# Gated attention and mixture of experts on one core: which work the last scatters and gathers wait for, and where the page table's words are loaded

## The chip, the cores and the metric

The kernel runs on one core of a Trainium2 chip. The metric is the device time of one execution in microseconds. Three runs of the kernel before took 591.7, 589.6 and 589.28 us; their median is 589.6 us. Each engine has its own queue of instructions: TensorE (PE, its weight loads PEld), VectorE (DVE), ScalarE (ACT), GpSimd (POOL) and SyncE (SP). Semaphores order them.

## The reference, cut to what matters

`x` has 8 batches of 512 rows with 256 columns; it is normalized by row. One branch is an attention over the columns, the other a shared expert plus a mixture of 32 experts of which each row takes six:

```
xn = layernorm(x)
q, k, v = xn @ Wq, xn @ Wk, xn @ Wv                        # per batch, 512 x 256
a = softmax((q.T @ k) / sqrt(8))                           # 256 x 256
s = (a @ v.T).T @ Wo
scores = softmax(xn @ gate.T)                              # 4096 x 32
keep the 3 best of 8 groups of 4, then the 6 best experts; weights divided by their sum
y = sum over e of combine[:, e] * ((silu(xn @ w1[e].T) * (xn @ w3[e].T)) @ w2[e].T)
shared = (silu(xn @ sw1.T) * (xn @ sw3.T)) @ sw2.T
out = x + s * silu(y + shared)
```

## The kernel before, in words

**First phase, by batch.** For each batch of 512 rows (four tiles of 128) TensorE computes the attention with the help of the 256 x 256 product of the normalized rows with themselves, and the shared expert. The products of a batch have semaphores: `s_s_ps` for the scores, `s_y_ps` for the shared expert's two halves, `s_r_ps` and `s_m_ps` for two products of 256 x 256, `s_at_ps` for the two halves of the attention's output. DVE picks each row's six experts and gives each of the 24,576 pairs of row and expert a place in a buffer in memory, `slots_d`, which is cut into 224 pages of 128 rows. A page belongs to one expert. GpSimd writes the rows there with 24 scatters a batch (an indirect DMA of 128 rows each, line 487), 192 in all. Before some of them it waits for a product of TensorE (`let_pass`, lines 463 to 474).

**Second phase, the expert loop.** The 224 pages are done as 112 pairs. The loop is not a loop in the program: `in_steps` (line 86) writes out steps, and in each step a stage handles the pair that is its lead ahead. For TensorE a step is: turn pair s's hidden rows (`turn_hidden`, line 845), the output product of pair s - 2 (`expert_out`, line 857), turn the rows of pair s + 5 (`turn_rows`, line 818), and the two up products of pair s + 3 (`hidden`, line 835). Odd pairs up to 23 are turned by DMA (`DMA_TRANSPOSE`, line 403), so `turn_rows` has nothing to do for them; all others are turned by TensorE. SP loads the slots of each pair (lines 403 and 407). The first 14 pairs may be loaded when seven batches are scattered, as far as DVE has found them full; from pair 14 on SP waits for all scatters (line 393). ACT copies, DVE splits, ACT evicts the output of a pair, and SP stores it back over the pair's slots (line 412).

**The page table.** Which expert a page has is known only at run time. DVE computes it, TensorE turns the column into a row, and DVE copies it as 38 words (six pages a word, five bits each) to one partition (`table_row`, line 1034). TensorE's sequencer needs the words in registers, because an expert's weights are found by an address made from them (`weights_at`, lines 799 to 802): shifts, masks and sums in registers stand between the matmuls of line 835 and line 857. In the kernel before, two loads of 19 words each (lines 795 to 797, by `registers`, whose load has line 68) stand ahead of the whole expert loop.

**Third phase, overlapped.** GpSimd fetches the results with 192 gathers (line 508): 32 tiles of rows, six each. A gather waits for the store of the pairs in which its rows can be, for a free place in a ring of 16, and for TensorE's turned rows (`s_eT_ps`) or turned hidden rows (`s_ehT_ps`) of a later pair. DVE adds the six results of a tile with their weights (line 1133), ACT applies silu (line 662), DVE multiplies with the attention's output and adds x (lines 1141, 1146), and SP stores the tile.

**Where the words lie.** `w_packed` is a place in the large buffer `early`. The ring of the gathers, `gath`, is at the beginning of the same buffer.

Of the kernel before, what the change touches and what calls it, by code (L numbers as in the profile page):

```python
# [12 lines left out]
I32 = mybir.dt.int32  # L13
# [7 lines left out]
TB = S // P  # L21
# [64 lines left out]
def in_steps(*stages):  # L86

    for s in range(min(-lead for _, lead, _ in stages), max(n - lead for _, lead, n in stages)):
        for stage, lead, n in stages:
            if 0 <= s + lead < n:  # L90
                stage(s + lead)


def gated_attention_moe(nc, x, wq, wk_, wvT, wo, gwT, wexp, sw13T, sw2T, out):
    with ExitStack() as ctx:
# [71 lines left out]
        xT = [v.rearrange("p (c n) -> p c n", c=2 * HC) for v in x_halves]  # L167

        gath = early[:, 0:GATH_RING * H].rearrange("p (k c) -> p k c", k=GATH_RING)
        at = raw_at[0] + HALF * WEXP  # L170
        w_packed = early[0:1, at:at + WORDS]
        assert at + WORDS <= GATH_RING * H <= (1 + XN_RING) * TB * H + HC * S
        at = (1 + XN_RING) * TB * H + HC * S
        y_e = early[:, at:at + RING * H].rearrange("p (k c) -> p k c", k=DEEP)
        at += RING * H
        x_l, ysh_l, g_l, o_l = ([early[:, at + (2 * n + k) * H:at + (2 * n + k + 1) * H] for k in range(2)] for n in range(4))
        assert at + 8 * H <= places["at"] + HALF * WEXP
        w16 = w_all[:].bitcast(F16)

        full, gfull = TB * E, TB * GROUPS  # L180
# [263 lines left out]
        def _(pool):  # L444
# [18 lines left out]
            def let_pass(b, n):  # L463

                nxt = b + 1 < B
                due = {4: (s_y_ps, 2 * b + 1), 7: (s_r_ps, b + 1), 9: (s_y_ps, 2 * b + 2),
                       11: (s_m_ps, b + 1), 15: (s_at_ps, 2 * b + 2)}
                if nxt:
                    due.update({2: (s_lg_ps, b + 2), 13: (s_cnt, b + 2), 17: (s_ab_ps, HC * b + HC + 1),
                                19: (s_a_ps, b + 2), 21: (s_xt_ps, 2 * b + 6) if b + 2 < B else (s_a_ps, b + 2)})  # L470
                else:
                    due[2] = (s_s_ps, b + 1)
                if n in due:
                    pool.wait_ge(*due[n])

# [19 lines left out]
            for at in range(GATHERS):  # L495
                pages = at + E
                complete = min(-(-pages // 2), PAIRS)
                for pair in range(stored, complete):
                    pool.wait_ge(s_store[pair % DEEP], 16 * (pair // DEEP + 1))
                stored = complete  # L500
                if at >= GATH_RING:
                    pool.wait_ge(s_acc, at - GATH_RING + 1)
                ahead = at // 2 + 18 + SOON
                if at % 2 == 0:
                    pool.wait_ge(s_ehT_ps, min(ahead, PAIRS))
                else:
                    pool.wait_ge(s_eT_ps, turns(min(ahead + SOON + 1, PAIRS - 1)))
                pool.indirect_dma_start(gath[:, at % GATH_RING, :], None, slots_d[:, :],  # L508
                                        bass.IndirectOffsetOnAxis(ap=slot_at[:, rank_of(at):rank_of(at) + 1], axis=0)
                                        ).then_inc(s_gath[at % GATH_RING], 16)  # L510
# [162 lines left out]
        def _(pe):  # L673
# [111 lines left out]
            for b in range(B):  # L785
# [3 lines left out]
            pe.wait_ge(s_ident16, 1)  # L789
            pe.wait_ge(s_table, 1)  # L790
            pe.transpose(ps[0:1, 5, 0:P], table[:], ident[:]).then_inc(s_table_ps, 1)
            pe.wait_ge(s_tables, 1)
            pe.wait_ge(s_y, 2 * B)

            half = WORDS // 2
            packed = [word for at in (0, half)
                      for word in registers(nc, ENG.PE, w_packed.bitcast(I32), at, half, 0, (1 << 31) - 1)]

            def weights_at(tile):

# [47 lines left out]
            def expert_out(p):  # L848
# [9 lines left out]
                                       w16[:, bass.ds(at + (w_low * WEXP + HC * 2 * I), H)],  # L858
                                       start=(n == 0), stop=(n == 2))
                mm.then_inc(s_ey_ps, 1)  # L860
            in_steps((turn_hidden, 0, PAIRS), (expert_out, -LATE, PAIRS), (turn_rows, SOON + 2, PAIRS), (hidden, SOON, PAIRS))


        @block.vector
# [336 lines left out]
```

## Time and profile before

| | us |
|---|---|
| median of three runs | 589.6 |
| the profiled execution | 589.88 |
| its span, first to last instruction | 588.1 |
| TensorE busy | 518.2 (88%) |
| DVE busy | 469.7 (80%) |
| GpSimd busy | 388.6 (66%) |
| ACT busy | 370.5 (63%) |

The mean granted clock of TensorE is 0.944 of full speed. The chain of work that ended last is 50% TensorE, 19% GpSimd, 16% DVE, 10% "issue" (time in which an engine waited for nothing that the profile shows) and 4% DMA. A row of the section below names an engine, a line of the program, the operation and its tiles (out<-in). Times are microseconds from the start of the span. The last group's rows have minimum, median and maximum of a duration in ns, then the first and the last start; PEldq is TensorE's sequencer, which reads the queue ahead of the array.

### The profile page before, as it was taken

The page shows a single profiled execution, that of the slowest core. Times are in us where ns is not written, and L with a number is a line of the kernel's source. Part 1 is how long each engine was busy: PE and PEld are TensorE (multiplying, and loading weights), DVE is VectorE, ACT ScalarE, POOL GpSimd, SP SyncE. Part 2 cuts the span into 40 slices and gives each one's busy share as a digit, 9 for nine tenths or more (in the row PEclk, how much of TensorE's full clock was granted, in tenths as well). Part 3 has the DMA queues.
Part 4 walks back from the last instruction along what each step waited for, and adds up shares of the span by engine and source line. Part 5 has one row for each costly group of instructions (what it writes and reads, how often), then busy time and mean ns, then how long its engine had stood idle before and what let it go on. Part 6 is the DMA issues. An engine that isn't in the chain of part 4 may idle for free.

```text
span 588.1 us, 14473 instructions
## 1 busy us (share of the span) xinstructions
PE 518.2 (88%) x4095; PEld 441.8 (75%) x4095; DVE 469.7 (80%) x1443; ACT 370.5 (63%) x606; POOL 388.6 (66%) x402
## 2 busy tenths in 40 slices
PE   7779898989889799856999999999999999999920
PEld 6457676767677677545999999999999999999910
DVE  6996989888997889890544468888888888888984
ACT  5645756584847574633565777777777777777720
POOL 1047777777777777787400577777777767777773
PEclk9969999998999899996999999999999999999965
DMA  8999999988888453466999899999999999999893
GB/s 302 419 374 348 382 349 365 329 281 290 301 268 286 143 206 135 153 232 183 235 223 251 279 337 342 337 370 352 347 344 364 347 341 357 350 354 350 279 292 94
DMA packets 111288, 174.80 MB, mean 297 GB/s; under 512 B 25072, under 2 KB 68848, under 8 KB 110320
## 3 DMA queue, kind: packets, MB, share of 16 engines
q1 hardware_dynamic: 87280, 108.29, 54.9%
q0 software_dynamic: 18432, 50.36, 26.2%
q10 hardware_dynamic: 5504, 15.24, 7.1%
q8 instruction: 40, 0.66, 0.4%
q14 instruction: 32, 0.26, 0.1%
HBM read 78.41 MB, written 92.27 MB: 290 GB/s over the span
## 4 chain that ended last, share of the span: by engine, by line
PE 50%; POOL 19%; DVE 16%; issue 10%; DMA 4%; ACT 1%; DVEq 0%; ACTq 0%; POOLq 0%
PE ps L835 24%; POOL slots_d L487 18%; PE ps L857 11%; PE ps L818 7%; PE ps L845 4%; DMA slots_d<-work,slot_at 2%; DMA early<-slots_d,slot_at 1%; PE ps L710 1%; PE ps L732 1%; DVE w_all L1050 1%; DVE sw L1133 1%; DVE stats L877 1%; POOL early L508 1%; DMA s_all<-in_x 1%; DVE gains L1023 1%
## 5 line engine op out<-in xcount | busy, mean ns | idle before, releaser
L508 POOL DMA_INDIRECT early<-slots_d,slot_at x192 | 192.1, 1001 | 100.5 <-DMA slots_d<-early 39.0
L487 POOL DMA_INDIRECT slots_d<-early,slot_at x96 | 96.8, 1009 | 61.0 <-issue 26.8
L487 POOL DMA_INDIRECT slots_d<-work,slot_at x96 | 97.4, 1015 | 29.3 <-issue 28.7
L835 PE MATMUL ps<-w_all,xnT 128*128 x798 | 99.3, 275 | 0.4 <-ACT xnT L647 0.4
L668 ACT ACTIVATE early<-ps 128x512 f32<-128x512 f32 x112 | 66.7, 597 | 45.2 <-PE ps L857 43.7
L1133 DVE SCALAR_TENSOR_TENSOR sw<-early,wk,sw 128x256 f32<-128x256 f32 x160 | 77.7, 486 | 7.6 <-DMA early<-slots_d,slot_at 4.2
L835 PEld LDWEIGHTS ps<-w_all,xnT 128*128 128x128 f16 x798 | 75.8, 99 | 8.7 <-issue 0.7
L647 ACT ACTIVATE xnT<-ps 128x1024 f16<-128x1024 f16 x67 | 68.1, 1018 | 11.0 <-PE ps L818 11.0
L818 PE MATMUL ps<-ident,work 128*128 128x128 f16 x796 | 61.4, 221 | 9.6 <-issue 9.6
L653 ACT ACTIVATE work<-ps 128x256 f32<-128x256 f32 x112 | 43.1, 385 | 35.1 <-PE ps L835 35.1
L818 PEld LDWEIGHTS ps<-ident,work 128*128 128x128 f16 x796 | 53.4, 99 | 12.0 <-issue 9.8
L857 PE MATMUL ps<-w_all,work 128*128 x447 | 61.4, 274 | 0.0
L1159 DVE CAST work<-ps 128x256 f16<-128x256 f32 x75 | 31.6, 422 | 35.7 <-PE ps L845 33.6
L1152 DVE SCALAR_TENSOR_TENSOR work<-ps,work 128x256 f32<-128x256 f32 x112 | 46.4, 414 | 13.0 <-ACT work L653 12.9
L710 PE MATMUL ps<-early,work 128*128 128x256 f32 x128 | 36.0, 431 | 17.5 <-ACT work L533 17.5
L835 PE MATMUL ps<-w_all,sw 128*128 x396 | 48.6, 273 | 0.0
L857 PEld LDWEIGHTS ps<-w_all,work 128*128 128x128 f16 x447 | 43.6, 98 | 4.8 <-issue 0.5
L710 PEld LDWEIGHTS ps<-early,work 128*128 128x128 f32 x128 | 26.0, 209 | 25.4 <-ACT work L533 21.0
L718 PE MATMUL ps<-xnT,sw 128*128 128x512 f16 x192 | 44.0, 379 | 0.0
L845 PE MATMUL ps<-ident,work 128*128 128x128 f32 x223 | 42.7, 273 | 1.1 <-DVE work L1152 1.1
L835 PEld LDWEIGHTS ps<-w_all,sw 128*128 128x128 f16 x396 | 37.4, 98 | 3.8
L726 PE MATMUL ps<-early,work 128*128 128x256 f32 x128 | 36.4, 435 | 1.2 <-DVE work L1044 1.2
(164 smaller groups left out, 960.9 us busy)
## 6 DMA issues: line engine op xcount, KB each, us to landing
slots_d<-early SPq DMA_DIRECT2D x112, 256.0 KB
work<-slots_d SPq DMA_DIRECT2D x100, 256.0 KB
slots_d<-pad SPq DMA_DIRECT2D x7, 3072.0 KB, 27.5
w_all<-in_wexp ACTq DMA_DIRECT2D x7, 1536.0 KB
slots_d<-work SPq DMA_DIRECT2D x1, 5120.0 KB, 19.8
s_all<-in_x SPq DMA_DIRECT2D x8, 512.0 KB, 10.1
ysh_d<-work ACTq DMA_DIRECT2D x8, 512.0 KB, 8.3
early<-ysh_d SPq DMA_DIRECT2D x32, 128.0 KB
```

The costliest lines, as they stand in the source:

```text
L487: pool.indirect_dma_start(slots_d[:, :], bass.IndirectOffsetOnAxis(ap=slot_at[:, at:at + 1], axis=0), split[b % XN_RING][:, t, :], None).t ...
L508: pool.indirect_dma_start(gath[:, at % GATH_RING, :], None, slots_d[:, :], bass.IndirectOffsetOnAxis(ap=slot_at[:, rank_of(at):rank_of(at) ...
L647: act.activation(x_halves[n % 3], turned_pair(p), ACT.Copy).then_inc(s_eT, 1)
L668: act.activation(y_e[:, p % DEEP, :], ps[:, 2 + p % 2, :], ACT.Copy, scale=1.0 / W_UP).then_inc(s_ey, 1)
L710: mm = pe.matmul(ps[:, bank, m * H:(m + 1) * H], lhs[:, k, m * P:(m + 1) * P], rhs[:, k, :], start=(k == 0), stop=(k == HC - 1))
L718: mm = pe.matmul(ps[:, 4 + 2 * m + w, :], sw13[:, w_low, w, k, m * P:(m + 1) * P], xnT16[:, x_low, k, :], start=(n == 0 and k == 0), stop= ...
L818: mm = pe.transpose(turned_pair(p)[:, at:at + P], slot16[:, at_slot(p) + h, low, c * P:(c + 1) * P], ident16[:])
L835: mm = pe.matmul(ps[:, 5 + p % 2, h * 2 * I:(h + 1) * 2 * I], turned_x(p)[:, x_low * HC + k, h * P:(h + 1) * P], w16[:, bass.ds(at + (w_lo ...
L845: mm = pe.transpose(turned_hidden(p)[:, h * P:(h + 1) * P], h_e[p % 2][:, h, :], ident[:])
L857: mm = pe.matmul(ps[:, 2 + p % 2, h * H:(h + 1) * H], hT_e[p % 3][:, h_low, h, :], w16[:, bass.ds(at + (w_low * WEXP + HC * 2 * I), H)], s ...
L1133: dve.scalar_tensor_tensor(acc[:, k, :], gath[:, at % GATH_RING, :], wk[:, rank_of(at):rank_of(at) + 1], ysh_l[k] if at % TOP_K == 0 else ...
L1152: dve.scalar_tensor_tensor(h_e[p % 2], up(p)[:, :, 1, :], 1.0 / (X_UP * W_UP), silu_e[p % 2], ALU.mult, ALU.mult).then_inc(s_eh, 1)
```

## The change: what it does, and the diff

- **Scatters of the last batch.** The waits that GpSimd has before scatters 2, 4, 7, 9, 11 and 15 of the last batch go. It waits before scatter 0 for `s_r_ps`, before 1 for the second half of the shared expert, before 2 for `s_m_ps`, before 5 and 7 for the two halves of the attention's output.
- **The last 12 gathers.** From gather 180 on the wait on turned rows or turned hidden rows is replaced by one on `s_ey_ps`, the finished output products: 110 for gather 180, 111 for 181, 112 (all) from 182 on.
- **The words.** The two loads of 19 words are gone. A fourth stage of the loop, `load_word`, stands between `turn_rows` and `hidden`, one pair further ahead than `hidden`; for every third pair it loads one word. Before the first it waits for DVE's copy (`s_tables`), which TensorE no longer does ahead of the loop. `w_packed` moves to another place in `early`, outside the ring of the gathers.

```diff
-        at = raw_at[0] + HALF * WEXP
+        at = raw_at[1] + HALF * WEXP
         w_packed = early[0:1, at:at + WORDS]
-        assert at + WORDS <= GATH_RING * H <= (1 + XN_RING) * TB * H + HC * S
+        assert GATH_RING * H <= (1 + XN_RING) * TB * H + HC * S
...
-        assert at + 8 * H <= places["at"] + HALF * WEXP
+        assert at + 8 * H <= raw_at[1] + HALF * WEXP
...
                 else:
-                    due[2] = (s_s_ps, b + 1)
+                    due = {0: (s_r_ps, B), 1: (s_y_ps, 2 * B), 2: (s_m_ps, B), 5: (s_at_ps, 2 * B - 1), 7: (s_at_ps, 2 * B)}
...
-                if at % 2 == 0:
+                if at >= GATHERS - 2 * TOP_K:
+                    pool.wait_ge(s_ey_ps, min(at - GATHERS + 2 * TOP_K + PAIRS - 2, PAIRS))
+                elif at % 2 == 0:
                     pool.wait_ge(s_ehT_ps, min(ahead, PAIRS))
...
-            pe.wait_ge(s_tables, 1)
             pe.wait_ge(s_y, 2 * B)
 
-            half = WORDS // 2
-            packed = [word for at in (0, half)
-                      for word in registers(nc, ENG.PE, w_packed.bitcast(I32), at, half, 0, (1 << 31) - 1)]
+            packed = []
+
+            def load_word(p):
+                if p == 0:
+                    pe.wait_ge(s_tables, 1)
+                if 2 * p % FIELDS == 0:
+                    packed.extend(registers(nc, ENG.PE, w_packed.bitcast(I32), 2 * p // FIELDS, 1, 0, (1 << 31) - 1))
...
-            in_steps((turn_hidden, 0, PAIRS), (expert_out, -LATE, PAIRS), (turn_rows, SOON + 2, PAIRS), (hidden, SOON, PAIRS))
+            in_steps((turn_hidden, 0, PAIRS), (expert_out, -LATE, PAIRS), (turn_rows, SOON + 2, PAIRS),
+                     (load_word, SOON + 1, PAIRS), (hidden, SOON, PAIRS))
```

## Rows read from the trace of the kernel before

**Rows 1.** Busy time by stretch: stretch, its length, busy time by engine, PEclk, DMA share, GB/s.

```profile
350.00:400.00 50.00, 50.00 (x537) 46.13 (x534) 43.15 (x108) 37.89 (x63) 38.07 (x39) 1.00 1.01 346
```

**Rows 2.** TensorE in order of time, early expert loop: start, length, what.

```profile
285.42 1.47 PE L835 MATMUL ps<-w_all,xnT 128*128 x12
287.61 1.47 PE L835 MATMUL ps<-w_all,work 128*128 x12
```

**Rows 3.** The chain that ended last, head of the expert loop: start, length, what.

```profile
261.89 7.90 issue
269.79 1.03 PE ps L818 x8
...
272.10 4.71 PE ps L835 x24
```

**Rows 4.** TensorE and GpSimd in order of time, last products and gather 180.

```profile
560.80 0.83 PE L857 MATMUL ps<-w_all,work 128*128 x6
...
564.17 0.82 PE L857 MATMUL ps<-w_all,work 128*128 x3
...
564.77 0.99 POOL L508 DMA_INDIRECT early<-slots_d,slot_at  x1 [0.30 <-DVE sw L1133]
```

**Rows 5.** The chain that ended last, at the last gather.

```profile
579.08 2.92 DMA early<-slots_d,slot_at
```

**Rows 6.** Line 68, the loads of registers.

```profile
L68 PEldq TENSOR_LOAD <-early x2: 2317/3877/5437, 261.9 to 264.3; - x2
L68 SPq TENSOR_LOAD <-ready_at x1: 1597/1597/1597, 257.2 to 257.2; - x1
```

**Rows 7.** TensorE's last products and two of the last batch's scatters.

```profile
252.44 1.89 PE L710 MATMUL ps<-work,early 128*128 128x256 f32 x8
...
255.76 3.72 PE L726 MATMUL ps<-work,early 128*128 128x256 f32 x16 [1.44 <-ACT work L610]
...
257.85 0.96 POOL L487 DMA_INDIRECT slots_d<-work,slot_at  x1 [0.30 <-issue]
...
286.57 0.96 POOL L487 DMA_INDIRECT slots_d<-work,slot_at  x1 [0.30 <-issue]
```

**Rows 8.** SP's queue in order of time: first loads of slots.

```profile
259.04 0.33 SPq L407 DMA_DIRECT2D work<-slots_d  x1
...
262.36 0.44 SPq L407 DMA_DIRECT2D work<-slots_d  x1
...
266.28 2.56 SPq L403 DMA_TRANSPOSE work<-slots_d  x2
```

**Rows 9.** DMA issues: count, KB each, median us from issue to landing.

```profile
early<-in_wexp SPq DMA_DIRECT2D x2, 768.0 KB, 5.5
```

**Rows 10.** DVE in order of time: its last work ahead of the expert loop.

```profile
261.81 2.08 DVE L1050 SCALAR_TENSOR_TENSOR w_all<-early,w_all 128x256 f16<-128x256 f32 x6
```

**Rows 11.** Busy time by stretch, as rows 1: where TensorE's clock changes.

```profile
262.00:263.00 1.00, 0.00 (x0) 0.00 (x0) 1.00 (x4) 0.00 (x0) 1.00 (x1) 0.70 0.87 215
...
276.00:277.00 1.00, 1.00 (x14) 0.91 (x13) 0.00 (x0) 0.15 (x1) 0.69 (x2) 0.97 0.34 123
```

**Rows 12.** Lines 835 and 828, TensorE's sequencer and array, in five stretches.

```profile
L835 PEldq ALU_OP  x3: 32/36/36, 454.0 to 454.8; - x3
L835 PEld LDWEIGHTS ps<-w_all,xnT x2: 97/98/98, 455.4 to 455.4; 128*128 128x128 f16 x2
...
L835 PEldq ALU_OP  x5: 32/36/36, 284.9 to 287.3; - x5
L835 PEld LDWEIGHTS ps<-w_all,xnT x12: 97/98/98, 285.4 to 286.5; 128*128 128x128 f16 x12
...
L828 PEldq EVENT_SEMAPHORE  x17: 51/51/51, 284.8 to 322.7; - x17
...
L828 PEldq EVENT_SEMAPHORE  x3: 51/51/51, 320.3 to 325.1; - x3
...
L828 PEldq EVENT_SEMAPHORE  x72: 51/51/51, 351.3 to 538.1; - x72
```

## The prediction

> **What bounds the kernel now.** I read four things in this order: busy times by stretch, TensorE's order in time and the chain of waits at the start of the expert loop, the queues of SP and TensorE's sequencer there, and the end. In the loop TensorE is busy 50.00 of 50 us at full clock [rows 1]; a step takes 2.19 us without turned rows [rows 2] and 2.63 with them (72 waits of line 828 from 351.3 to 538.1 [rows 12]). Up to pair 24 the two alternate, 2.41 on average. So from 272 us to 565 us the time is TensorE's. Two stretches are not. In the head of the loop the chain shows 7.90 us of "issue" from 261.89 (DVE has just copied the page table), then the first turned rows at 269.79 and the first expert products at 272.10 [rows 3]. In the tail GpSimd issues the last gathers some 1.3 us apart, the last at 579.08, and a transfer follows [rows 4, 5].
>
> The 7.90 us are the 38 words of the page table: two loads of 19 registers on TensorE's queue, 2317 and 5437 ns, from 261.9 and 264.3 [rows 6]. TensorE does nothing else meanwhile.
>
> **The scatters' waits.** Five waits on earlier scatters replace six on later ones. The last batch's scatters are 1.27 us apart, number 2 at 257.85, so number 0 at 255.3, 5 at 261.7 or later, 7 later still. The products that they would wait for are done: m, before which r and y stand in TensorE's order, starts at 252.44 and ends by 254.4, 3.5 us before scatter 2 and ahead of scatter 0 too; the attention halves end by 257.7 and 259.5 (255.76 + 3.72) [rows 7], 4 us before scatters 5 and 7. What stands behind a waiting scatter is the rest of them, up to 286.57, and behind these SP's load of pair 14. No wait holds, and none that goes did: cost 0, at most one scatter's 1.3 us either way.
>
> **The gathers' waits.** Gather 180 starts at 564.77, the others follow. It will want expert product 110, which starts at 560.80 and takes 0.83; the last product of all ends at 564.17 + 0.82 = 565.0, before gather 181 [rows 4]. Cost 0. The gathers before are tied to TensorE, so if TensorE comes earlier they come earlier by as much, and the tail keeps its length. The bound of a loss is that of the slack between the last product and gather 182, 2.3 us; no gain is possible, since GpSimd's issue sets the pace.
>
> **The words: the head.** The first turned rows no longer stand behind a word. They need pair 0's slots, which SP issues at 259.04 [rows 8]. When such a 256 KB load lands isn't printed; the nearest rows are 2.92 us for a gather of 128 KB, from start to the end of its transfer [rows 5], and 5.5 for the 768 KB weight loads [rows 9]. I take 3.0, near the row of like size. Pair 0's rows turn at 262. Next in TensorE's queue come one word, pair 2's rows, and then pair 0's products. Pair 2's slots are issued at 262.36 [rows 8], land at 265.4, and turning takes 1.03 at the lower clock [rows 3]; the first products start at 266.45 instead of 272.10: **-5.65 us**. A landing after 5.5 us leaves -3.15. DVE's last low weights (261.81 + 2.08 [rows 10]) don't bind; SP issues the other four of the first six pairs without TensorE, by 266.28 + 2.56 = 268.84 [rows 8], and these are used from 269 on at one each 2 us.
>
> **The clock.** The granted clock is half (0.50, 1.2 GHz) from some point in 262 to 263 and back at 2.4 GHz at the start of 276 to 277 [rows 11], 6.2 us after the work resumed. With the same 6.2 us after 265.4 it is back at 271.6: 5.2 us of half clock behind the first products instead of 3.9, 1.3 us more, half of it lost: **+0.6**; 0 if it comes back as far behind the products as before, +1.3 at twice that.
>
> **The words in the loop.** Every third pair now has a load just ahead of its products, on TensorE's sequencer, which runs ahead of the array; behind it stand the address arithmetic and the 24 instructions of that pair. A load costs what the lead doesn't cover. The lead in the dense part is 1.4 us (register instructions of a pair's products from 454.0, its first weights at 455.4); in the early part 0.5 (284.9 and 285.4), of which the arithmetic itself takes some 0.4 [rows 12]. The sequencer's wait of line 828 comes 17 times from 284.8 to 322.7, 2.37 us apart, against the array's 2.41: it gains 0.04 a step, and has gained about 0.46 when the dense part begins. From 320.3 to 325.1 it makes a step in 2.4 [rows 12]; the dense array needs 2.63, so there it has 0.2 a step, 0.6 over three.
>
> The price of one load: 14 registers took 1597 ns, 19 took 2317 and 5437 [rows 6]; 0.11, 0.12 and 0.29 us each. From both sides: at least 0.12, at most the 1.6 us of the smallest load, if that were all a fixed cost; but five registers more cost 0.72 more. I take TensorE's mean, 7.75/38 = 0.20, and 0.05 for one more instruction: 0.25. Of the seven loads of pairs 3 to 21 the first falls in the half clock, where the array is slow and hides it: 6 x 0.25 - 0.46 = **+1.1**; +0.6 at 0.17 a load, +1.6 at 0.34. Of the 30 from pair 24 on each is under the 0.6 of room: **0**; without that cover they would cost 7.5.
>
> **Pair 14.** SP loads it when all scatters have landed: 286.57 + 2.9 = 289.5 by the gather's row [rows 5, 7], and its own landing at 292.5 or later (5.5: 295). Its rows are turned five steps of 2.41 after 287.61, at about 299.5 [rows 2]; 4 us earlier is 295.4. Cost 0, but it caps the gain: at 6.9, or 4.4 at the late end.
>
> **Sum.** -5.65 + 0.6 + 1.1 = -3.95. The profiled execution took 589.88 (span 588.1 and 1.8 around it): 585.9. The median of the three runs is 0.3 below it: **585.7 us**.
>
> **Rivals.**
> *A, the loads are hidden everywhere.* For it: TensorE has no gap in the early part. Against: the 0.5 us of lead. -5.65 + 0.6 = -5.05: 584.5.
> *B, a load of one word has a fixed cost*, the case on the other side. A load of c costs 7c - 0.46 early and, over 0.6, 30(c - 0.6) - 1.0 in the dense part (1.0 is the spare lead, spent once). That eats the head's 5.05 at 37c = 24.5, c = 0.66. From there the kernel is slower: at c = 1.0 by 12.5, 602; at 1.6 by 34.7. For it: no load of one register stands in the trace, and a stall of a saturated TensorE is paid in full. Against: three loads whose time goes with their registers.
> *C, c between 0.45 and 0.66:* the early part pays, the dense part hardly: at 0.55, 3.4 back, -1.7: 587.9; at 0.66, 589.6.
> *D, the head doesn't shrink as it says:* the slots land late (5.5) and the first products gain 3.15; less 1.7, -1.4: 588.2.
> The Trainium skill (DMA: Bandwidth & Descriptors, "Latency and other measured facts") gives a tensor load into registers a floor of about 600 ns; the skill's Runtime: NRT & Kernel Launch ("Instruction fetch mechanics") gives about 200 ns a register even in bulk. The trace agrees with the second and cannot show the first. By the first page the estimate is 0.6 to 0.65 a load and C's upper end, by the second my forecast.
>
> **Chances.** Forecast 0.62 with a range of its own of 584.9 to 587.2; A 0.15, B 0.08, C 0.09, D 0.06. Within 0.5%, 2.95 us, a measurement of this kernel can't be told from no change: faster is under 586.65. Of the forecast some 0.50 lies there, with A and a little of C and D 0.67; B makes slower 0.08; the rest is same, 0.25. The range holds all but B and A's far edge: 584.0 to 589.6.
>
> **What would show it.** 38 one-word loads on TensorE's queue of 0.2 to 0.3 us; first turned rows near 262, first expert products near 266.5; full clock from 271 or 272; between 275 and 325 about 1 us of gaps of TensorE ahead of some pairs' products, and none in the dense part; the last scatter at the same 286 to 287; the last gather 4 us earlier. Loads over 0.6, or dense steps over 2.63, mean B. A first product after 268 means D. No gaps and 584 to 584.7 mean A.

## The result: 592.9 us, a little slower

In 21 runs of each kernel on the same chips the changed kernel took 592.9 us (median; 590.04 to 595.42) and the kernel before 589.51 (587.3 to 593.96). The ratio is 1.005 with a 95% interval of 1.0032 to 1.0069. The profiled execution took 593.56, its span 591.8. So the change costs some 3 us where 4 were forecast to be won.

Two lines of the page of the changed kernel: the engines (busy time, share, instructions), and the chain that ended last, by engine.

```profile
PE 523.2 (88%) x4095; PEld 435.0 (74%) x4095; DVE 469.6 (79%) x1443; ACT 370.2 (63%) x606; POOL 381.9 (65%) x402
...
PE 56%; DVE 16%; POOL 14%; issue 8%; DMA 3%; ACT 1%; SPq 1%; DVEq 0%; ACTq 0%; POOLq 0%
```

The share of TensorE is as before, its busy time 5 us longer. The page says nothing more; the loop has to be cut into stretches. Line 835 of before is 840 here, 818 is 823, 857 is 862, 828 is 833, 508 is 510.

**The head.** The chain that ended last, changed kernel, 257 to 271 us (start, length, what):

```profile
257.03 1.58 SPq L68
...
259.34 1.32 SPq L403
...
262.14 2.99 DMA work<-slots_d
...
265.18 1.03 PE ps L823 x8
266.22 4.50 PE ps L840 x24
```

The 7.90 us of "issue" [rows 3] are gone. In their place stand SP's own load of 14 registers, its issues of the transposes, and the slots of pair 2, which land 2.99 us after their issue. The first products start at 266.22 on the chain, 5.9 us before the 272.10 of [rows 3].

**Four marks.** The products of pairs 2, 23 and 110, and the last gather. TensorE in order of time, kernel before (start, length, what; the last gather of before is in [rows 5]):

```profile
277.09 1.47 PE L835 MATMUL ps<-w_all,xnT 128*128 x12
...
326.56 1.47 PE L835 MATMUL ps<-w_all,work 128*128 x12
...
554.70 1.47 PE L835 MATMUL ps<-w_all,sw 128*128 x12
```

TensorE and GpSimd in order of time, changed kernel (in brackets the idle time before a row, and what ended it):

```profile
271.74 1.61 PE L840 MATMUL ps<-w_all,xnT 128*128 x12 [0.18 <-DVE work L1158]
...
324.39 1.52 PE L840 MATMUL ps<-w_all,work 128*128 x12 [0.64 <-DVE work L1158]
...
560.25 1.59 PE L840 MATMUL ps<-w_all,sw 128*128 x12 [0.58 <-issue]
...
569.99 0.95 POOL L510 DMA_INDIRECT early<-slots_d,slot_at  x1 [0.87 <-PE ps L862]
...
582.89 0.95 POOL L510 DMA_INDIRECT early<-slots_d,slot_at  x1 [0.30 <-issue]
```

Start and length added, the changed kernel stands at 273.35, 325.91 and 561.84 against 278.56, 328.03 and 556.17. That is 5.2 us ahead, then 2.1 ahead, then 5.7 behind, and 3.8 behind at the last gather:

| stretch | forecast | measured |
|---|---|---|
| head and clock, to pair 2's products | -5.05 | -5.2 |
| early part, to pair 23's | +1.1 | +3.1 |
| dense part, to pair 110's | 0 | +7.8 |
| tail, to the last gather | 0 | -1.9 |
| sum | -3.95 | +3.8 |

**The dense part.** The sequencer's wait ahead of the products and the loads of words, changed kernel (minimum, median, maximum in ns; first and last start in us; the first row is of the whole execution, the others are of single stretches):

```profile
L68 PEldq TENSOR_LOAD <-early x38: 297/726/1154, 261.8 to 559.0; - x38
...
L68 PEldq TENSOR_LOAD <-early x29: 391/791/1079, 331.2 to 559.0; - x29
...
L833 PEldq EVENT_SEMAPHORE  x70: 51/51/51, 351.1 to 537.8; - x70
...
L68 PEldq TENSOR_LOAD <-early x1: 1072/1072/1072, 356.0 to 356.0; - x1
```

TensorE in order of time around the load at 356.0, changed kernel:

```profile
354.00 0.61 PE L823 MATMUL ps<-ident,work 128*128 128x128 f16 x8
354.45 1.47 PE L840 MATMUL ps<-w_all,xnT 128*128 x12
...
356.63 0.61 PE L823 MATMUL ps<-ident,work 128*128 128x128 f16 x8
357.63 1.52 PE L840 MATMUL ps<-w_all,sw 128*128 x12 [0.38 <-DVE work L1158]
```

DVE in order of time, and the sequencer's wait ahead of these last products:

```profile
354.63 0.41 DVE L1158 SCALAR_TENSOR_TENSOR work<-ps,work 128x256 f32<-128x256 f32 x1
...
357.05 0.41 DVE L1158 SCALAR_TENSOR_TENSOR work<-ps,work 128x256 f32<-128x256 f32 x1
```

```profile
L833 PEldq EVENT_SEMAPHORE  x1: 51/51/51, 357.2 to 357.2; - x1
```

A load of one word takes 0.73 us in the median, not 0.25; in the dense part 0.79. From 351 to 538 the steps are (537.8 - 351.1)/69 = 2.71 us, where [rows 12] give (538.1 - 351.3)/71 = 2.63. The rows around 356 show one: the products of a pair come 3.18 us after those before. DVE is named as the releaser of the 0.38, but its work of line 1158 that these products need, that on the pair two before, had ended at 355.04 (354.63 + 0.41). The sequencer's wait for it stands right behind the load and is over at 357.2, before DVE's next work of that line ends (357.05 + 0.41). What ended the wait is the sequencer, coming out of a load that ran from 356.0 to 357.1. The windows say the same (columns as in [rows 1]; the first two are for the clock at the head, the last for the dense part):

```profile
269.00:270.00 1.00, 1.00 (x7) 0.74 (x6) 0.42 (x1) 0.20 (x1) 0.70 (x2) 0.54 0.62 22
270.00:271.00 1.00, 0.76 (x8) 0.47 (x6) 0.00 (x0) 0.26 (x1) 0.84 (x1) 1.00 0.30 73
...
350.00:400.00 50.00, 49.59 (x518) 44.31 (x517) 41.66 (x104) 36.46 (x62) 36.83 (x38) 1.00 0.99 337
```

The last row has 518 matmuls where [rows 1] have 537, although TensorE still reads 49.59 of 50 us busy. Part of each gap doesn't show: a row's time runs to its modelled end (0.61 for the turned rows at 356.63, though the next products can start 0.45 after them, as those at 354.45 do behind turned rows at 354.00), so 0.55 of delay reads as a gap of 0.38, and the twelve matmuls behind it take 1.52 for 1.47. A busy share of 99% hides a loss of 3%; counts and step lengths don't.

### The profile page after: what moved, and what is told of

Same layout as the page of the kernel before. It is cut to its first block, busy times and chain, and to the rows that moved or that the text cites. A ratio compares the mean times of both kernels' runs of the same rounds, so it can differ in the third digit from the quotient of the medians.

```text
span 591.8 us, 14510 instructions
## 1 busy us (share of the span) xinstructions
PE 523.2 (88%) x4095; PEld 435.0 (74%) x4095; DVE 469.6 (79%) x1443; ACT 370.2 (63%) x606; POOL 381.9 (65%) x402
## 4 chain that ended last, share of the span: by engine, by line
PE 56%; DVE 16%; POOL 14%; issue 8%; DMA 3%; ACT 1%; SPq 1%; DVEq 0%; ACTq 0%; POOLq 0%
PE ps L840 26%; POOL slots_d L487 14%; PE ps L862 11%; PE ps L823 7%; PE ps L850 4%; PE ps L712 2%; PE ps L728 2%; PE ps L720 2%; DVE sw L1139 2%; DVE stats L883 1%; PE ps L734 1%; DMA slots_d<-work,slot_at 1%; DVE xnT L935 1%; DMA s_all<-in_x 1%; DVE w_all L1056 1%
## 5 line engine op out<-in xcount | busy, mean ns | idle before, releaser
L510 POOL DMA_INDIRECT early<-slots_d,slot_at x192 | 186.6, 972 | 110.0 <-issue 42.9
L840 PE MATMUL ps<-w_all,sw 128*128 x396 | 51.1, 274 | 2.1 <-issue 0.8
L712 PE MATMUL ps<-early,work 128*128 128x256 f32 x128 | 35.8, 429 | 18.1 <-ACT work L535 18.1
L840 PEld LDWEIGHTS ps<-w_all,sw 128*128 128x128 f16 x396 | 33.2, 97 | 14.8 <-issue 8.6
L728 PE MATMUL ps<-work,early 128*128 128x256 f32 x128 | 31.4, 401 | 6.7 <-ACT work L612 6.7
```

Of the source, the lines that this page charges most:

```text
L712: mm = pe.matmul(ps[:, bank, m * H:(m + 1) * H], lhs[:, k, m * P:(m + 1) * P], rhs[:, k, :], start=(k == 0), stop=(k == HC - 1))
L840: mm = pe.matmul(ps[:, 5 + p % 2, h * 2 * I:(h + 1) * 2 * I], turned_x(p)[:, x_low * HC + k, h * P:(h + 1) * P], w16[:, bass.ds(at + (w_lo ...
```

## The experiments

The expectations name theories by a letter; each is told in words beside it. Medians are of runs on the same chip as those of the kernel before, and a ratio has its 95% interval.

**Which part loses: words alone.** The changed kernel with the waits of the kernel before.

```diff
-                    due = {0: (s_r_ps, B), 1: (s_y_ps, 2 * B), 2: (s_m_ps, B), 5: (s_at_ps, 2 * B - 1), 7: (s_at_ps, 2 * B)}
+                    due[2] = (s_s_ps, b + 1)
-                if at >= GATHERS - 2 * TOP_K:
-                    pool.wait_ge(s_ey_ps, min(at - GATHERS + 2 * TOP_K + PAIRS - 2, PAIRS))
-                elif at % 2 == 0:
+                if at % 2 == 0:
```

> The words are loaded one by one along the loop and w_packed lies in its new place, but the scatters and gathers wait as in the kernel before. Theory B (one load of a word costs a fixed 0.7 to 0.8 us on TensorE's sequencer, 37 of them take back more than the head gains): all of the change's 3 us are here, so 592.5 to 593 against 589.5 before. Rival W (the new waits of scatters and gathers cost time): 1 to 3 us less than the whole change, 590 to 591.5.

593.76 against 589.95, 1.007 (1.0049 to 1.0092). The dense part (from pair 23's products to pair 110's; 556.17 - 328.03 = 228.14 before) is 7.7 us longer, and the kernel's 38 loads have a median of 696 ns.

**Waits alone.** The kernel before with the new waits of GpSimd only (the diff above the other way round).

> Only the waits of the last batch's scatters and the last 12 gathers are changed; the 38 words are loaded in two loads of 19 ahead of the loop as before. Theory B: no change, 589.5 +- 0.6, since every new wait is met when it is reached. Rival W: slower by 1 to 3 us.

590.41 against 589.95, 1.0008 (0.9993 to 1.0023). Early and dense part are as long as before (49.5 and 228.14). The head stands 1.3 us later in this execution (first products at 273.36), but so does the sixth batch's last scatter (223.79 for 222.43), which lies ahead of every wait that was changed. So the whole loss is in the words; the waits are worth nothing that can be measured.

**Each word twice.** A second load of the same word, into a register that nothing reads.

```diff
-                    packed.extend(registers(nc, ENG.PE, w_packed.bitcast(I32), 2 * p // FIELDS, 1, 0, (1 << 31) - 1))
+                    at = 2 * p // FIELDS
+                    packed.extend(registers(nc, ENG.PE, w_packed.bitcast(I32), at, 1, 0, (1 << 31) - 1))
+                    registers(nc, ENG.PE, w_packed.bitcast(I32), at, 1, 0, (1 << 31) - 1)
```

> The changed kernel with every word loaded twice, the second load into a register that nothing reads. Theory B: 38 more loads of 0.73 + 0.06 us; one load a time already uses up the slack of three steps (0.6 us), so nearly all of it shows: 37 x 0.8 = 29 us more than the change, 620 to 624. Rival A (the sequencer hides loads, the loss is elsewhere, for instance in the address arithmetic that needs a fresh word): under 5 us more, 593 to 598.

592.59, 1.0036 (1.0009 to 1.0062), as the changed kernel. The trace has 38 loads, not 76: the second load isn't in the program that ran. Whether it fell out as unread or as a repeat of the first, the trace doesn't tell. This run says nothing on the price of a load. The next ones change how many loads there are, with every word used.

**19 words at the head, then four at a time.** Words 0 to 18 ahead of pair 1's rows, where TensorE waits for pair 2's slots anyway; from pair 57 on, four words at a time.

```diff
-                if 2 * p % FIELDS == 0:
-                    packed.extend(registers(nc, ENG.PE, w_packed.bitcast(I32), 2 * p // FIELDS, 1, 0, (1 << 31) - 1))
+                if 2 * p % FIELDS == 0 and len(packed) == 2 * p // FIELDS:
+                    at = len(packed)
+                    n = 19 if at == 0 else 4
+                    packed.extend(registers(nc, ENG.PE, w_packed.bitcast(I32), at, min(n, WORDS - at), 0, (1 << 31) - 1))
```

> The changed kernel, but 19 words come in one load at pair 0, while TensorE waits for pair 2's slots anyway, and the other 19 in five loads of up to four words from pair 57 on. Theory F (a load has a fixed part of some 0.6 us in the loop and some 0.1 us a register): a load of four takes 1.0 to 1.2 us, TensorE's lead of 1.4 us covers it but for 0.2 us, the head's 5.9 us stay: 584 to 585.5. Rival G (each register is a round trip of 0.7 us under traffic): a load of four takes 2.9 us, 1.9 us lost at each of five, 593.

588.06, 0.9965 (0.9947 to 0.9984); the dense part 5.35 longer than before, with five loads.

**19 at the head, then single words every fourth pair.** The same with one word at pairs 24, 28, 32 and so on, long before it is needed.

```diff
-                if 2 * p % FIELDS == 0:
-                    packed.extend(registers(nc, ENG.PE, w_packed.bitcast(I32), 2 * p // FIELDS, 1, 0, (1 << 31) - 1))
+                if p == 0 or p >= DMA_PAIRS and (p - DMA_PAIRS) % 4 == 0 and len(packed) < WORDS:
+                    packed.extend(registers(nc, ENG.PE, w_packed.bitcast(I32), len(packed), 19 if p == 0 else 1, 0, (1 << 31) - 1))
```

> The changed kernel with 19 words in one load at pair 0 (under the wait for pair 2's slots) and the other 19 one by one, every fourth pair from pair 24 on, each well ahead of its use. A single load took 0.73 us (median) in the change and the sequencer regains 0.18 us a step in the dense part. Theory P (a load is free as long as the lead of 1.4 us is regained before the next): 4 steps give 0.72 back, so next to nothing is lost, the head's 5.9 us stay: 583.5 to 585.5. Rival Q (TensorE loses most of every load, however far apart they are): 19 x 0.6 = 11 us lost, 593 to 596.

585.74, 0.9916 (0.9886 to 0.9947). The dense part has the length of before to the hundredth, 228.14.

**19 at the head, then single words every third pair from 57.** n = 19 at the first load, 1 at the others.

> As the paced kernel, but the last 19 words come one by one every third pair from pair 57 on, just where the changed kernel has them. Theory P: three steps give 0.54 back of 0.79, so 0.25 is lost at each of 19 loads, less the lead of 1.0 once: 3.7 us more than the paced kernel, 587.5 to 589. Rival Q: the same as the paced kernel.

588.76, 0.9972 (0.995 to 0.9994); the dense part 5.5 longer than before. Line 68 in these three kernels, in their order:

```profile
L68 PEldq TENSOR_LOAD <-early x6: 1551/2015/2610, 262.2 to 539.5; - x6
```

```profile
L68 PEldq TENSOR_LOAD <-early x20: 297/378/2222, 261.8 to 510.8; - x20
```

```profile
L68 PEldq TENSOR_LOAD <-early x20: 309/853/2284, 262.3 to 554.0; - x20
```

Two things stand out. The 19 words of the head took 2.2 to 2.3 us each time, as the first of the two loads in [rows 6]; the second one there took 5.4 for as many. And a load of four words (the last of three) took 1.55 to 2.6 us. The theory that I formed on this (R) was that every word costs a read of its own, and that a load has no fixed part.

**The gathers' traffic.** Of the 192 gathers only the first 16 are made, and the sums use what stands in their ring: the kernel leaves out the fetching of the other results. It asks whether the gathers' transfers make a load long.

```diff
-                pool.indirect_dma_start(gath[:, at % GATH_RING, :], None, slots_d[:, :],
+                if at < GATH_RING:
+                    pool.indirect_dma_start(gath[:, at % GATH_RING, :], None, slots_d[:, :],
...
-                    dve.wait_ge(s_gath[at % GATH_RING], 16 * (at // GATH_RING) + 16)
+                    dve.wait_ge(s_gath[at % GATH_RING], 16)
```

> The changed kernel with the first 16 gathers only; the other 176 are left out (DVE sums what the ring holds). Theory T (the loads are slow because of the gathers' traffic): from 325 us on a load takes 0.3 us as in the quiet stretch before, and the dense part goes at 2.63 us a step. Rival U (what slows a load is the rest, SP's loads and stores of slots): loads stay at 0.6 to 0.9 us from 325 us on and the loop is as long as in the change.

One run, 581.95 (less work, so the total isn't compared). The loads of the dense part:

```profile
L68 PEldq TENSOR_LOAD <-early x29: 372/543/937, 330.1 to 551.8; - x29
```

543 ns for 791 (818, 802 and 849 in three more kernels with all gathers and a load every third pair): the gathers are a part of a load's time, not the whole. The dense part is 1.4 us over that of before instead of 7.8.

**A load at every pair.** 112 loads, each used by its own pair.

```diff
-                if 2 * p % FIELDS == 0:
-                    packed.extend(registers(nc, ENG.PE, w_packed.bitcast(I32), 2 * p // FIELDS, 1, 0, (1 << 31) - 1))
+                word = registers(nc, ENG.PE, w_packed.bitcast(I32), 2 * p // FIELDS, 1, 0, (1 << 31) - 1)[0]
+                packed.append(word)
...
-                word, n = packed[tile // FIELDS], tile % FIELDS
+                word, n = packed[tile // 2], tile % FIELDS
```

> The changed kernel with a load of the pair's word ahead of every pair's products, 112 loads instead of 38, each used. Theory B: a step of the sequencer is 2.45 + 0.79 = 3.24 us against 2.63 of the array in the dense part (88 pairs, 0.6 each) and 0.4 to 0.8 each in the early part: 55 to 65 us more than before's loop, less the head's 5.9: 635 to 655. Rival A (loads are hidden): under 600.

One run, 619.9. Line 68 and the sequencer's wait:

```profile
L68 PEldq TENSOR_LOAD <-early x112: 296/342/1092, 263.4 to 585.8; - x112
...
L833 PEldq EVENT_SEMAPHORE  x64: 51/51/51, 352.9 to 538.9; - x64
```

Slower than all others, but shorter than I had expected, since the loads are: 49.9 us in all, 0.45 each. A step takes (538.9 - 352.9)/63 = 2.95 us. Here the sequencer is always the later one, so a step without a load would take it 2.95 - 0.45 - 0.05 = 2.45 (the 0.05 is the prediction's estimate for one more instruction). The array's is 2.63. The difference is what the sequencer can gain in a step: 0.18, the value that the expectations before this run had used too.

**Two words per load, every sixth pair.** n = 2.

> The changed kernel with two words a load, every sixth pair. Theory R (in the loop a load takes about 0.33 + 0.42 us a register, from 0.75 for one and 2.0 for four): 1.2 us a load. Three loads in the early part cost 3.3, the 15 in the dense part exceed the spare lead of 1.0 and the slack of 1.1 by 0.2 each, 3.4; with the head's -5.9, 2.2 that the early part loses without any load, and 0.8 regained in the tail: +2.2, 592. Theory F (0.6 fixed, 0.1 a register): 0.8 us, hidden in the dense part: 588.

587.91, 0.9968 (0.9944 to 0.9992). The 19 loads took 538 to 1569 ns, 868 in the median, and the dense part is 2.1 longer.

**Four words per load, every twelfth pair.** n = 4, from word 0, so at words 0, 4, 8 and on.

> The changed kernel with four words a load, every twelfth pair. Theory R: 2.0 us a load; the slack of twelve steps (2.2 us) would regain it, but the lead holds 1.0 at once, so 1.0 is lost at each of 8 loads of the dense part and 1.8 at the one in the early part: +4.8 in all, 594. Theory F: 587. Theory S (only the rate counts: what is regained between two loads, not how long one is): 589 to 590.

585.56, 0.994 (0.9923 to 0.9957).

```profile
L68 PEldq TENSOR_LOAD <-early x10: 328/363/955, 264.1 to 541.8; - x10
```

Four words in 363 ns, half of what one word took in the changed kernel. This refutes my theory of one read a word. But the loads of four words at words 19, 23 and on had taken 1.55 to 2.6. What differs is where they start.

**Eight words at the head, then single ones every third pair from 24.** n = 8 at the first load, 1 at the others.

> The changed kernel with eight words in one load at pair 0 and single words from pair 24 on as in the change: no load between the second and the 24th pair. Theory B: the seven loads of the early part are worth 1.7 us, so 1.7 under the change, 591; its dense part as long as the change's, 235.9 us against 228.1 before. Rival: the early part's 4 us of loss are not the loads' at all, and the time stays at 592.9.

590.2, 1.0013 (0.9994 to 1.0033). The early part has the 49.5 us of before, with the first products as early as in the changed kernel (266.07). So what the early part of the changed kernel loses is lost to its loads. The dense part is 5.1 us longer, with 29 loads, but not evenly: up to pair 64 it has lost nothing (6.5 us ahead of before at both ends), and all of it goes after that. Line 68 from 325 to 415 us and from 415 to 560:

```profile
L68 PEldq TENSOR_LOAD <-early x12: 297/346/577, 326.4 to 413.2; - x12
```

```profile
L68 PEldq TENSOR_LOAD <-early x17: 414/802/1206, 421.1 to 551.9; - x17
```

The same loads at the same distance take 0.35 us first and 0.80 later. Up to 421 us, while the lead is whole or nearly so, a load starts 1.1 to 1.3 us after the start of the products ahead of it; from 437 on it starts 1.4 to 1.7 us after them.

**Four words per load, shifted by one.** The first load takes word 0 alone, the others four from words 1, 5, 9 and on. Against the kernel of fours the loads are shifted by one word in four, and by it they stand at pairs 3, 15, 27 and on instead of 12, 24, 36.

```diff
-                    n = 4
+                    n = 1 if at == 0 else 4
```

> As the kernel with four words a load, but the first load takes one word, so that the others start at words 1, 5, 9 and so on instead of at multiples of four. Theory L (up to four words that start at a multiple of four are one read of about 0.3 us; any other word is a read of its own): loads of 1.2 to 2.5 us instead of 0.3 to 0.9, each 0.5 to 1 us over TensorE's lead, so 3 to 8 us slower than e10_four: 589 to 594. Rival M (what matters is the moment at which a load falls, not its address): as e10_four, 585 to 586.

591.73, 1.003 (1.0007 to 1.0053), the dense part 8.5 longer.

```profile
L68 PEldq TENSOR_LOAD <-early x11: 305/1807/2757, 261.8 to 558.2; - x11
```

**The kernel before with 20 and 18 words for 19 and 19.** The second load now starts at word 20.

```diff
-            half = WORDS // 2
-            packed = [word for at in (0, half)
-                      for word in registers(nc, ENG.PE, w_packed.bitcast(I32), at, half, 0, (1 << 31) - 1)]
+            packed = [word for at, n in ((0, 20), (20, WORDS - 20))
+                      for word in registers(nc, ENG.PE, w_packed.bitcast(I32), at, n, 0, (1 << 31) - 1)]
```

> The kernel before with its words loaded as 20 and 18 instead of 19 and 19, nothing else. Theory L: 5 reads and 4 + 2 reads of 0.3 us, 3.3 us in place of 7.75, so the expert loop starts 4.4 us earlier (but no earlier than pair 2's slots land and turn): 585 to 586. Rival M: 7.8 us as before, 589.5.

585.95 against 590.1, 0.994 (0.9919 to 0.996).

```profile
L68 PEldq TENSOR_LOAD <-early x2: 1603/1727/1851, 262.9 to 264.8; - x2
```

The chain of this kernel at the head:

```profile
262.84 3.60 issue
266.44 1.03 PE ps L817 x8
...
268.75 3.35 PE ps L834 x22
```

The same 38 words in 3.45 us instead of 7.75, and "issue" at 3.60 instead of 7.90 [rows 3]. Two numbers changed in the kernel before bring what the whole change was forecast to bring.

**All words at the head, behind the first turned rows.** The changed kernel with loads of 20 and 18 at pair 0, and none in the loop.

```diff
-                if 2 * p % FIELDS == 0:
-                    packed.extend(registers(nc, ENG.PE, w_packed.bitcast(I32), 2 * p // FIELDS, 1, 0, (1 << 31) - 1))
+                if p == 0:
+                    for at, n in ((0, 20), (20, WORDS - 20)):
+                        packed.extend(registers(nc, ENG.PE, w_packed.bitcast(I32), at, n, 0, (1 << 31) - 1))
```

> The changed kernel with all 38 words loaded at pair 0, as 20 and 18, under the wait for pair 2's slots, and no load in the loop. Theory L: 3.3 us from 262.0, done by 265.4 when pair 2's slots land; TensorE starts its products 5.6 to 5.9 us earlier than before, loses 1 to 2 in the early part to pair 14's wait for the scatters, and has the 228.1 us dense part of before: 584.5 to 585.5. Rival M: 7.8 us of loads, 588 to 589.

585.37, 0.9933 (0.9907 to 0.9959): the lowest median of all, but by the ratios within the error that of the kernel before with 20 and 18 words (0.994), of the one with a load every fourth pair (0.9916) and of aligned fours (0.994). TensorE in order of time:

```profile
261.80 0.50 PE L824 MATMUL ps<-ident,work 128*128 128x128 f16 x6
265.66 1.01 PE L824 MATMUL ps<-ident,work 128*128 128x128 f16 x8 [3.36 <-DMA work<-slots_d]
266.46 2.77 PE L841 MATMUL ps<-w_all,xnT 128*128 x12
```

The two loads lie from 262.2 to 265.6, inside the wait for pair 2's slots. The first products start 5.6 us earlier than before and the dense part is 228.14 again. Since `w_packed` has its new place here and the loads take 1766 and 1611 ns, against 1851 and 1603 in the old one, its place isn't what made the words dear. Of the gain 1.2 us go back at pair 14, whose rows TensorE waits for. The chain of the kernel with a load every fourth pair shows how:

```profile
285.19 6.12 DMA slots_d<-work,slot_at
...
291.37 2.81 DMA work<-slots_d
...
294.31 0.61 PE ps L823 x8
```

GpSimd issues the last scatters at 285 to 287, the last has landed at 291.3, and only then may SP load pair 14.

**Two more early pairs.** The same with 16 pairs that may be loaded before the last batch is scattered.

```diff
-EARLY = 14
+EARLY = 16
```

> As e14_head38, but 16 pairs instead of 14 may be loaded before the last batch's scatters have landed, if DVE found them full. Theory C (in all kernels with a short head TensorE waits about 1 us for pair 14, whose load waits for the scatters): the wait before pair 14's rows goes, and SP's load of 16 registers is four reads instead of the five for 14, so the first slots come 0.3 us sooner: 1 to 1.5 us under e14, 583.5 to 584.5. Rival: the early part's loss has another cause, and the time stays at 585.4.

585.5 against 589.73, 0.9913 (0.9879 to 0.9947). SP's waits from 266 to 300, in the kernel with all words at the head, and with 16 early pairs (time in all, times, longest):

```profile
SPq L407 <- POOLq L493: 3.9, 1, 3.9
```

```profile
SPq L407 <- POOLq L493: 0.3, 1, 0.3
```

The wait is gone, TensorE has none up to 325, and its early part is 49.5 us for 51.1. The profiled execution isn't shorter, since its head is later: SP's load of the ready words starts at 259.7 for 257.2, the words' loads at 264.3 for 262.2, the first products at 268.7 for 266.5. But this execution is late before anything that the two pairs touch: the sixth batch's last scatter starts at 224.84 for 222.38, and over all traces that scatter lies between 221.1 and 224.8. So the edit takes away the wait, and whether the 1.5 us show in the time these runs don't tell: 0.9913 and 0.9933 have intervals that overlap.

## Why the prediction was wrong

**The step that failed** is the price of one load in "The words in the loop", and with it the cover of the dense part. A load was put at 0.20 us a register plus 0.05, 0.25 in all, under the 0.6 of room that three steps give, so the 30 loads from pair 24 on were put at nothing. In the dense part a load took 0.77 us in the mean, 0.82 with the 0.05, and three steps give 0.54: the dense part lost 7.8 us, more than the head had won. The price was wrong in two places.

*The reading of [rows 6].* I averaged two loads that I took for alike (7.75/38). They weren't. A load that starts at a multiple of four words takes as long as one read for each four words and one for each word left over; any other load takes as long as one read for every word. By this 19 words from word 0 are four fours and three singles, 7 reads, 2317 ns; 19 words from word 19 are 19 reads, 5437; 14 are 3 fours and 2 singles, 5 reads, 1597. That is 0.29 to 0.33 us a read. In the kernel before with 20 and 18 words it is 0.37 (5 reads, 1851) and 0.27 (6 reads, 1603); the first load of a kernel is the dearer one throughout, for one word 0.62 to 0.80 us in six kernels where the shortest of the same kernels take 0.3. That the start counts is shown by 19 + 19 against 20 + 18, where the loads stand at the same place and nothing else differs; fours from 0 against fours from 1, at other pairs, agree. That the fours are single reads is my reading of the durations, and what a single read is inside the chip no trace shows.

*The loop.* Rightly read, [rows 6] give 0.3 us for one word, 0.35 with the 0.05. That is still under the room, and the forecast would have been 6 x 0.35 - 0.46 = 1.6 for the early part instead of 1.1, and still 0 for the dense one: 586.2. So the reading of the rows is not what turned the gain into a loss. What did is that the same load takes 0.77 in the dense part of the loop, 2.6 times what it takes at best (0.30), and no row before the change showed a load inside the loop.

The three loads that spoke "against B" (time that goes with the registers) lie 2.6 times apart, 0.11, 0.12 and 0.29 a register, and I averaged over that instead of asking for its reason. The forecast of 0.2 was below every single load that the runs show.

The Trainium skill (DMA: Bandwidth & Descriptors, "Latency and other measured facts") gives the tensor load a floor of about 600 ns and says that the compiler unrolls it four times. Measured are 297 ns at least and 726 in the median, so the floor isn't one here, but nearer to the loop's loads than my 0.25. Whether that four has to do with the four of these runs, no run shows. The other figure that I cited, about 200 ns a register (Runtime: NRT & Kernel Launch, "Instruction fetch mechanics"), holds for neither kind here: 0.09 (1851 ns for 20 words from word 0) and 0.29. That page describes these loads as loads from HBM, and the words here lie in SBUF.

**Rival B happened, at c of 0.8 to 0.9.** Its formula for the dense part, 30(c - 0.6) - 1.0, gives the measured 7.8 at c = 0.89. Its mechanism can be followed load by load in the traces: the lead is 1.0 us at most, each load takes its own time and 0.05 out of it, each step gives 0.18 back, and what a load takes over what is left is lost. The load of pair 24 stands ahead of pair 23's products, since `load_word` runs one pair ahead of `hidden`; it took 1.15 us, so the changed kernel enters the dense part with its lead spent.

| kernel | loads in the dense part | loss by this sum, us | measured |
|---|---|---|---|
| changed | 29 | 8.1 | 7.8 |
| words alone | 29 | 7.5 | 7.7 |
| few gathers | 29 | 1.5 | 1.4 |
| every pair | 87 | 27.6 | 28.2 |
| fours from word 19 | 5 | 5.3 | 5.35 |
| single words from pair 57 | 19 | 5.35 | 5.5 |
| single words every fourth pair | 18 | 0 | 0 |
| eight at the head, then single | 29 | 5.0 | 5.1 |
| twos | 14 | 2.0 | 2.1 |
| fours from word 0 | 7 | 0 | 0.03 |
| fours shifted by one | 8 | 8.5 | 8.5 |

The 0.18 comes from the kernel with a load at every pair, so that row is no proof; the others are. They are sensitive to it: at 0.17 or 0.19 a step the first would be 8.9 or 7.2. So the mechanism (lead, gain in a step, loss above it) was right, the gain in three steps a tenth too high (0.6 for 0.54), and the price of a load wrong by a factor of three.

**What was right.** The head: -5.65 forecast for the first products; 272.10 and 266.01 to 266.22 are -5.9 to -6.1, and 3.0 us for the slots' landing was 2.99. The clock is back at 2.4 GHz at the end of 269 to 270 (the windows above), 4.7 us after the work resumed at 265.2 and not 6.2 as before; behind the first products that is 3.9 us (269.9 less 266.0) as in the kernel before, so of the prediction's cases for the clock it was the one with 0, and the +0.6 wasn't paid. At pair 2's products, head and clock together, it is -5.2 for -5.05, and that this is so near is in part luck: of the 6.1 at the first products 0.9 was lost on the way to pair 2's, 0.24 of it to the slots of pair 4 and the rest in the rows behind the load at 270.97. The prediction had that load hidden under the half clock; it came 1 us after the clock was back. The scatters' and the gathers' waits at 0: the kernel with the waits alone has 1.0008. In the changed kernel one gather waited 0.87 instead of 0.30 for a product (the row at 569.99), because TensorE ends later there.

**What was missed beside it.** The early part lost 3.1 instead of 1.1, all of it to loads: the kernel with eight words at the head, which has only pair 24's there (378 ns), loses nothing. Up to pair 22's products the changed kernel loses 2.2. The six loads behind the first were priced by 6c - 0.46; they took 0.45 us in the mean, with the 0.05 c = 0.50, which gives 2.5. The other 0.85 is pair 24's load. The prediction counts seven loads ahead of pair 23's products; there are eight, for the reason told above.

Pair 14 costs the changed kernel nothing, as forecast: when its rows come, TensorE is only 3.8 us ahead of before. It caps the kernels that lose less in front of it. I had the last scatter landing at 289.5; in the kernels with a wait for pair 14 it landed at 291.3 or later, and behind that wait they are 4.0 to 5.1 ahead. In the kernel with eight words at the head SP could load pair 14 at 289.1, there is no wait, and it stays 6.5 ahead. So neither of my two values for the cap, 6.9 and 4.4, holds for all; it moves with the landing of the last scatter.

The tail gained 1.9 where I had put nothing. From pair 110's products to the last gather it is 22.6 to 23.0 us in the kernels whose dense part is as long as before, and 20.3 to 21.8 in those whose dense part is longer (the one with few gathers aside). The reading that fits is that a TensorE that comes later lets the gathers catch up; no run tests it by itself.

The range, 584.0 to 589.6, left out the side on which the time fell. B had 0.08, with a break-even at 0.66 us a load. Nothing in the trace said that the loop makes 0.8 of 0.3, but nothing excluded it, and a second load more than twice as long as the first was a row that none of my terms explained; its unexplained part should have gone into B's chance.

**What stays open** is why a single load takes 0.3 us at one time and 1.1 at another. The gathers account for part of it. The traces show one thing more that goes with it, the point of the step at which a load starts. With the lead whole it is 1.11 us after the start of the products ahead of it, and there the loads are short: a median of 322 ns in the dense part of the kernel with a load every fourth pair. In the changed kernel, whose lead is spent, it is 1.36 to 1.66 us, and the median is 791. With a load at every pair it is 1.84 to 2.17 us, and the median 355. The kernel with eight words at the head goes from the first kind to the second by itself, after 421 us. A long load at 421 (762 ns) stands at the change, so one long load seems to bring the next ones to where they are long as well, which is an argument and not a test: after 415 us the loads of every fourth pair are longer too (494 ns for 314). What a transfer does at that point of the step no run shows. By the sum above, loads of 0.77 at every fourth pair would lose about 0.8 us (0.82 less 0.72 at each of 18, less the lead), so most of what that kernel won over the changed one could come from its longer time to recover as well; no run separates the two.

## What to carry to other kernels

Load registers at the start of a group of four words and in groups of four, and place the loads where the engine waits for something else anyway. Where two rows of the same operation and size differ by a factor of two, don't average over them: ask what differs (here where they start), since a mended cause may bring the whole gain with a smaller change. A stall on the queue ahead of a saturated engine is free only up to its lead, and comes back at the rate at which the queue is faster than the engine (0.18 us in a step of 2.63 here): spread such stalls out, or make few of them. A price read where the queue is quiet need not hold inside a loop full of transfers (0.30 and 0.77 here). And count matmuls and steps rather than the busy share to see what they cost.

## What the runs showed of the hardware

- Four words from a multiple of four cost TensorE's queue about as much as one: 328 and 297 ns at least. Shifted by one word they took 1.8 us in the median, and 38 words took 3.45 us as 20 + 18 and 7.75 as 19 + 19.
- A single load of one word took from 0.30 to 1.2 us in the dense part (337 GB/s in the changed kernel): 322 ns in the median where it started 1.11 us after the products ahead of it, 791 where it started 1.36 to 1.66 us after them. With 176 of the 192 gathers left out it was 543.
- TensorE's sequencer could stall for 1.0 us without the array losing time, and won 0.18 us of that back in a step of 2.63.
- The clock was at half speed (1.2 GHz) until nearly 270 and then full, 4.7 us after TensorE resumed; in the kernel before it took 6.2 [rows 11]. Behind the first expert products it was 3.9 us in both. TensorE had turned pair 0's rows at 261.8 and then stood idle for 2.8 us, where before it was idle from 260.2 to 269.8.
